# Adapter with generated weights: other tables of turns, downs, ups and stores, and the last chunks in quarters

## The edit

- The first piece of x is loaded before the last chunk of Wdd, pieces 1 to 6 one or two chunks earlier, and the last piece before the last chunk of Wdu, not behind it. TensorE turns the first two units of x ahead of the products of the last two chunks of Wdd.
- Four turns and three downs stand before the first chunk of Wdu (two and one before); unit 14 is turned before the last chunk, and only unit 15 after it.
- The last chunk of Wdd and the last of Wdu are loaded, transposed and multiplied in four quarters (Wdd: whole before; Wdu: loaded in two halves, transposed in a half and two quarters).
- Three batches, not two, have their first ups in quarters of D. 19 units of up are issued before the last chunk, as before, and now one more before the last group is turned; 33 units in all (34 before), 20 of them finished by GpSimd (21 before). Unit 15's down stands before the last five units.
- The stores of rows 4 to 7 of batch 2 and of rows 0 to 3 of batch 3 are one store of whole rows each (1 MB), where each was two stores of half the columns (512 KB); the last four rows of batch 3 are stored one row at a time (256 KB), before two at a time.
- While the chunks of Wdd run, behind its first four, TensorE repeats one or two 512-column matmuls into an unused bank after most chunks.

```diff
-EARLY = 2
+EARLY = 3
 UNITS = [(b, i, 4, q * QD, QD) for q in range(2) for b in range(EARLY) for i in range(0, I, 4)]
-UNITS += [(b, i, 2, 0, HALF) for b in range(EARLY, B) for i in range(0, I, 2)][:-2]
+UNITS += [(3, i, 2, 0, HALF) for i in range(0, 4, 2)]
 UNITS += [(b, i, 4, 2 * QD, QD) for b in range(EARLY) for i in range(0, I, 4)]
-UNITS += [(2, 0, 4, 2 * QD, QD), (2, 4, 2, 2 * QD, QD), (2, 6, 2, 2 * QD, QD)]
 UNITS += [(0, 0, 2, 3 * QD, QD), (0, 2, 2, 3 * QD, QD), (0, 4, 4, 3 * QD, QD)]
 UNITS += [(b, i, 4, 3 * QD, QD) for b in range(1, B - 1) for i in range(0, I, 4)]
-UNITS += [(B - 1, i, 2, HALF, HALF) for i in range(0, I - 4, 2)]
-UNITS += [(B - 1, i, 2, c, HALF) for i in range(I - 4, I, 2) for c in (0, HALF)]
+UNITS += [(3, 0, 4, 2 * QD, QD), (3, 0, 4, 3 * QD, QD)] + [(3, i, 1, 0, D) for i in range(4, I)]
 UP_UNITS = len(UNITS)
 BANK_COLS = 2 * HALF
-POOL_UNITS = 21
+POOL_UNITS = 20
 UP_RING = 3
 
-TURN_AT = {0: 2, 1: 3, 2: 4, 3: 5, 4: 6, 5: 7, 8: 8, 9: 9, 10: 10, 11: 11, 12: 12, 13: 13}
-DOWN_AT = {0: 1, 1: 2, 2: 3, 3: 4, 4: 5, 5: 6, 6: 7, 9: 8, 10: 9, 11: 10, 12: 11, 13: 12, 15: 13}
-LAST_DOWNS = (DOWN_UNITS - 2, DOWN_UNITS - 1)
-assert list(TURN_AT.values()) == list(range(2, LAST_DOWNS[0]))
-assert list(DOWN_AT.values()) == list(range(1, LAST_DOWNS[0]))
-UP_COUNT = {8: 1, 9: 1, 14: 2, 16: 1, 17: 1, 18: 2, 19: 1, 20: 2, 21: 1, 22: 1, 23: 1, 24: 1, 25: 1, 26: 1, 27: 1, 28: 1}
+EARLY_TURNS, EARLY_DOWNS = 4, 3
+TURN_AT = {0: 4, 1: 5, 2: 6, 3: 7, 4: 8, 5: 9, 8: 10, 9: 11, 10: 12, 12: 13, 28: 14}
+DOWN_AT = {0: 3, 1: 4, 2: 5, 3: 6, 4: 7, 5: 8, 7: 9, 8: 10, 10: 11, 11: 12, 14: 13}
+assert list(TURN_AT.values()) == list(range(EARLY_TURNS, DOWN_UNITS - 1))
+LATE = (DOWN_UNITS - 2, DOWN_UNITS - 1)
+assert list(DOWN_AT.values()) == list(range(EARLY_DOWNS, LATE[0]))
+UP_COUNT = {9: 1, 11: 1, 12: 1, 13: 1, 14: 1, 15: 1, 17: 1, 18: 1, 19: 1, 20: 1, 21: 1, 22: 1, 23: 2,
+            25: 2, 26: 1, 27: 2}
 UP_AT, UP_BEFORE_LAST = {}, 0
 for _t, _n in UP_COUNT.items():
     UP_AT[_t] = list(range(UP_BEFORE_LAST, UP_BEFORE_LAST + _n))
     UP_BEFORE_LAST += _n
...
-BANK_USE = [("x", m) for m in range(4)]
+UP_BEFORE_DOWN = {LATE[0]: POOL_UNITS + 6, LATE[1]: POOL_UNITS + 8}
+assert UP_BEFORE_LAST == POOL_UNITS - 1
+
+
+BANK_USE = [("x", m) for m in range(2 * EARLY_TURNS)]
 for _t in range(STEPS):
     if _t in TURN_AT:
         BANK_USE += [("x", 2 * TURN_AT[_t]), ("x", 2 * TURN_AT[_t] + 1)]
     BANK_USE += [("up", e) for e in UP_AT.get(_t, ())]
-BANK_USE += [("x", m) for m in range(2 * LAST_DOWNS[0], 2 * LAST_DOWNS[1] + 2)]
-BANK_USE += [("up", e) for e in range(UP_BEFORE_SUM, UP_UNITS)]
+BANK_USE += [("up", UP_BEFORE_LAST), ("x", 2 * LATE[1]), ("x", 2 * LATE[1] + 1)]
+BANK_USE += [("up", e) for e in range(POOL_UNITS, UP_UNITS)]
 USE_OF = {use: k for k, use in enumerate(BANK_USE)}
 
-X_LOAD_AT = {0: 0, 2: 1, 4: 2, 6: 3, 10: 4, 12: 5, 14: 6}
-
-
-
-STORES = [(b, slice(0, I), slice(0, HALF)) for b in range(B - 1)] + [(B - 1, slice(0, 4), slice(0, HALF))]
+X_LOAD_AT = {0: 1, 2: 2, 4: 3, 6: 4, 10: 5, 12: 6, 30: 7}
+
+
+
+STORES = [(b, slice(0, I), slice(0, HALF)) for b in range(2)] + [(2, slice(0, 4), slice(0, HALF))]
 STORES += [(0, slice(i, i + 2), slice(HALF, D)) for i in range(0, 4, 2)] + [(0, slice(4, I), slice(HALF, D))]
-STORES += [(b, slice(i, i + 4), slice(HALF, D)) for b in range(1, B - 1) for i in range(0, I, 4)]
-STORES += [(B - 1, slice(0, 4), slice(HALF, D))]
-STORES += [(B - 1, slice(i, i + 2), slice(0, D)) for i in range(4, I, 2)]
-
-
-LAST_K = [(0, K // 2), (K // 2, K * 3 // 4), (K * 3 // 4, K)]
+STORES += [(1, slice(i, i + 4), slice(HALF, D)) for i in range(0, I, 4)] + [(2, slice(0, 4), slice(HALF, D))]
+STORES += [(2, slice(4, I), slice(0, D)), (3, slice(0, 4), slice(0, D))]
+STORES += [(B - 1, slice(i, i + 1), slice(0, D)) for i in range(4, I)]
+
+
+LAST_K = [(k, k + K // 4) for k in range(0, K, K // 4)]
...
+            def load_last(chunk, slot, summed, part_loaded):
+                sp.wait_ge(chunk_summed, summed)
+                for n, (k0, k1) in enumerate(LAST_K):
+                    sp.dma_start(w[:, slot, k0 * H:k1 * H], chunk[:, k0 * H:k1 * H]
+                                 ).then_inc(part_loaded[n - 1] if n else w_loaded[slot], 16)
+
             def load_x(h):
                 b, i = X_PIECES[h]
                 sp.dma_start(xs[:, b, i], x_rows[b, :, i]).then_inc(x_loaded[h], 16)
@@ -256,10 +265,14 @@
             def turn(it):
                 for u in range(TURN_CHUNKS):
                     c = TURN_CHUNKS * it + u
+                    if isinstance(it, int) and c == CHUNKS - 1:
+                        load_x(0)
+                        load_last(wdd_chunks[c], u, c - RING_D + 1, last_loaded_d)
+                        continue
...
+            def transpose_last(slot, part_loaded):
+                for n, (k0, k1) in enumerate(LAST_K):
+                    if n:
+                        dve.wait_ge(part_loaded[n - 1], 16)
+                    transpose(slot, k0, k1)
...
-            add_bu(0)
-            add_bu(1)
+            for j in range(EARLY_TURNS):
+                add_bu(j)
...
+            def sum_last(first_turned, slot, a):
+
+                for n, (k0, k1) in enumerate(LAST_K):
+                    sum_chunk(first_turned + n, 1, slot, a, k0, k1, final=k1 == K)
+
+            def keep_busy(count):
+
+
+                for _ in range(count):
+                    nc.tensor.matmul(bank[0][:, 0:D], ident[:], base_d[:], start=True, stop=True)
...
+                    if isinstance(it, int) and c == CHUNKS - 2:
+                        turn_x_unit(0)
+                        turn_x_unit(1)
+                        turn_down_group(GROUPS - 2, 0)
...
+                    if not is_first(it) and not (isinstance(it, int) and u == LOWS):
+                        keep_busy(1 if u % LOWS == 0 else 2)
...
-            turn_x_unit(0)
+            turn(0)
+            with pe.Fori(1, TURNS - 1) as it:
+                turn(it)
+            turn(TURNS - 1)
             turn_down_group(GROUPS - 1, (GROUPS - 1) % 2)
-            turn_x_unit(1)
+            turn_x_unit(2)
             down_unit(0)
+            turn_x_unit(3)
+            down_unit(1)
+            down_unit(2)
...
-            for n, (k0, k1) in enumerate(LAST_K):
-                sum_chunk(2 * CHUNKS + n, 1, slot_u(CHUNKS - 1), acc[1], k0, k1, final=k1 == K)
-            turn_x_unit(LAST_DOWNS[0])
+            sum_last(2 * CHUNKS + len(LAST_K) - 1, slot_u(CHUNKS - 1), acc[1])
+            up_unit(UP_BEFORE_LAST)
             turn_up_group(2 * GROUPS - 1)
-            turn_x_unit(LAST_DOWNS[1])
-            for e in range(UP_BEFORE_SUM, UP_BEFORE_DOWNS[0]):
-                up_unit(e)
-            down_unit(LAST_DOWNS[0])
-            for e in range(UP_BEFORE_DOWNS[0], UP_BEFORE_DOWNS[1]):
-                up_unit(e)
-            down_unit(LAST_DOWNS[1])
-            for e in range(UP_BEFORE_DOWNS[1], UP_UNITS):
+            turn_x_unit(LATE[1])
+            first = POOL_UNITS
+            for j in LATE:
+                for e in range(first, UP_BEFORE_DOWN[j]):
+                    up_unit(e)
+                first = UP_BEFORE_DOWN[j]
+                down_unit(j)
+            for e in range(first, UP_UNITS):
```

More of the change, by code:

```diff
@@ L80 @@
     UP_BEFORE_LAST += _n
-UP_BEFORE_SUM = UP_BEFORE_LAST
-UP_BEFORE_DOWNS = (UP_BEFORE_SUM + 5, UP_BEFORE_SUM + 7)
-assert UP_BEFORE_SUM < POOL_UNITS <= UP_BEFORE_DOWNS[0]
-BANK_USE = [("x", m) for m in range(4)]
+UP_BEFORE_DOWN = {LATE[0]: POOL_UNITS + 6, LATE[1]: POOL_UNITS + 8}
+assert UP_BEFORE_LAST == POOL_UNITS - 1
+BANK_USE = [("x", m) for m in range(2 * EARLY_TURNS)]
 for _t in range(STEPS):
@@ L92, with is_first @@
     BANK_USE += [("up", e) for e in UP_AT.get(_t, ())]
-BANK_USE += [("x", m) for m in range(2 * LAST_DOWNS[0], 2 * LAST_DOWNS[1] + 2)]
-BANK_USE += [("up", e) for e in range(UP_BEFORE_SUM, UP_UNITS)]
+BANK_USE += [("up", UP_BEFORE_LAST), ("x", 2 * LATE[1]), ("x", 2 * LATE[1] + 1)]
+BANK_USE += [("up", e) for e in range(POOL_UNITS, UP_UNITS)]
 USE_OF = {use: k for k, use in enumerate(BANK_USE)}
-X_LOAD_AT = {0: 0, 2: 1, 4: 2, 6: 3, 10: 4, 12: 5, 14: 6}
-STORES = [(b, slice(0, I), slice(0, HALF)) for b in range(B - 1)] + [(B - 1, slice(0, 4), slice(0, HALF))]
+X_LOAD_AT = {0: 1, 2: 2, 4: 3, 6: 4, 10: 5, 12: 6, 30: 7}
+STORES = [(b, slice(0, I), slice(0, HALF)) for b in range(2)] + [(2, slice(0, 4), slice(0, HALF))]
 STORES += [(0, slice(i, i + 2), slice(HALF, D)) for i in range(0, 4, 2)] + [(0, slice(4, I), slice(HALF, D))]
-STORES += [(b, slice(i, i + 4), slice(HALF, D)) for b in range(1, B - 1) for i in range(0, I, 4)]
-STORES += [(B - 1, slice(0, 4), slice(HALF, D))]
-STORES += [(B - 1, slice(i, i + 2), slice(0, D)) for i in range(4, I, 2)]
-LAST_K = [(0, K // 2), (K // 2, K * 3 // 4), (K * 3 // 4, K)]
+STORES += [(1, slice(i, i + 4), slice(HALF, D)) for i in range(0, I, 4)] + [(2, slice(0, 4), slice(HALF, D))]
+STORES += [(2, slice(4, I), slice(0, D)), (3, slice(0, 4), slice(0, D))]
```

(89 more changed lines are left out.)

## The computation

```python
# x (4, 1024, 512), h_lang = cond_256 (4, 128), DELTA_SCALE = 0.1, DIM = 512, BN = 128
dWd = ((h_lang @ Wdd.T + bdd) * DELTA_SCALE).reshape(B, BN, D)   # Wdd (65536, 128)
dWu = ((h_lang @ Wdu.T + bdu) * DELTA_SCALE).reshape(B, D, BN)   # Wdu (65536, 128)
Wd_b = Wd + dWd
Wu_b = Wu + dWu
down = relu(einsum('bld,bnd->bln', x, Wd_b) + bd)
up = einsum('bln,bdn->bld', down, Wu_b) + bu
return x + up
```

## The kernel as it stood

| | before |
|---|---|
| time, median of 3 | 209.74 us (209.58 to 209.85) |
| time of the profiled execution | 209.92 us |
| span of the profile | 208.0 us |
| PE busy | 168.5 us (81%) |
| DVE busy | 154.5 us (74%) |
| ACT busy | 57.4 us (28%) |
| POOL busy | 74.1 us (36%) |
| HBM read, written | 76.55 MB, 8.39 MB |

### One profiled run, no edit

How to read it: one execution, slowest core, us unless ns; L and a number is a source line. 1 busy time by engine, 2 the same in 40 slices (tenths; PEclk the granted TensorE clock), 3 DMA queues, 4 the chain that set the end, 5 groups by cost and what they waited for, 6 DMA issues and landing times.

```text
span 208.0 us, 2975 instructions
## 1 busy us (share of the span) xinstructions
PE 168.5 (81%) x1180; PEld 102.2 (49%) x1180; DVE 154.5 (74%) x58; ACT 57.4 (28%) x104; POOL 74.1 (36%) x59
## 2 busy tenths in 40 slices
PE   1045599938494959599999999999999998899991
PEld 0010045514041414178766856687667644569990
DVE  2368999789999999947646794485999988975272
ACT  2000101411111111025444534454435452425100
POOL 2000000000000000009558726987475988569200
PEclk9999999999888878799999999999999999999999
DMA  6999999999999999999999999999999999999897
GB/s 208 438 416 435 422 435 422 428 425 432 425 432 425 435 422 435 419 427 417 435 421 427 416 436 425 411 439 425 432 422 428 428 422 416 416 382 377 295 328 282
DMA packets 14151, 85.10 MB, mean 409 GB/s; under 512 B 950, under 2 KB 8123, under 8 KB 8892
## 3 DMA queue, kind: packets, MB, share of 16 engines
q1 hardware_dynamic: 14128, 84.94, 98.8%
q10 hardware_dynamic: 12, 0.00, 0.0%
HBM read 76.55 MB, written 8.39 MB: 408 GB/s over the span
## 4 chain that ended last, share of the span: by engine, by line
DMA 48%; PE 35%; DVE 13%; SPq 2%; issue 1%; DVEq 0%
DMA w<-in_L_cond_Wdd_dram 26%; DMA w<-in_L_cond_Wdu_dram 22%; PE acc L559 14%; DVE w L327 13%; PE bank L680 9%; PE dn L656 7%; PE bank L645 4%; SPq L250 1%; PE gt L573 1%; PE gt L589 1%; PE gt L576 1%; DVE xs L369 0%; SPq L278 0%; SPq L281 0%; SPq L282 0%
## 5 line engine op out<-in xcount | busy, mean ns | idle before, releaser
L327 DVE STREAM_TRANSPOSE w<-w 128x4096 f32<-128x4096 f32 (+2 forms) x34 | 142.2, 4190 | 38.1 <-DMA w<-in_L_cond_Wdu_dram 24.4
L559 PE MATMUL acc<-w,st 128*32 128x512 f32 (+2 forms) x544 | 73.4, 666 | 32.5 <-DVE w L327 32.5
L506 POOL TENSOR_TENSOR xs<-xs,bu_all 128x1024 f32<-128x1024 f32 x16 | 37.8, 2367 | 102.7 <-PE bank L645 102.6
L559 PEld LDWEIGHTS acc<-w,st 128*32 128x32 f32 x544 | 15.9, 119 | 69.4 <-issue 37.5
L680 PE MATMUL bank<-wu_b,down 128*128 128x128 f32 (+1 forms) x208 | 31.7, 303 | 0.0
L680 PEld LDWEIGHTS bank<-wu_b,down 128*128 128x128 f32 x208 | 27.7, 191 | 7.8 <-issue 5.0
L656 PE MATMUL dn<-xt,wd_b 128*128 128x256 f32 x128 | 30.5, 382 | 0.0
L513 POOL TENSOR_TENSOR xs<-up_s,xs 128x512 f32<-128x512 f32 (+1 forms) x21 | 25.3, 1222 | 11.3 <-ACT up_s L457 11.3
L656 PEld LDWEIGHTS dn<-xt,wd_b 128*128 128x128 f32 x128 | 23.1, 190 | 3.4 <-issue 0.8
L397 ACT ACTIVATE g_rows<-acc 128x512 f32<-128x512 f32 x16 | 9.6, 598 | 39.7 <-PE acc L559 39.7
L439 ACT ACTIVATE xt<-bank 128x512 f32<-128x512 f32 x32 | 17.4, 596 | 8.5 <-PE bank L645 8.5
(11 more groups left out here) (32 smaller groups left out, 31.0 us busy)
## 6 DMA issues: line engine op xcount, KB each, us to landing
w<-in_L_cond_Wdd_dram SPq DMA_DIRECT2D x16, 2048.0 KB, 12.6
w<-in_L_cond_Wdu_dram SPq DMA_DIRECT2D x15, 2048.0 KB, 22.8
xs<-in_x_dram SPq DMA_DIRECT2D x8, 1024.0 KB, 20.9
out_dram<-xs SPq DMA_DIRECT2D x9, 512.0 KB, 4.0
out_dram<-xs SPq DMA_DIRECT2D x3, 1024.0 KB, 21.4
w<-in_L_cond_Wdu_dram SPq DMA_DIRECT2D x2, 1024.0 KB, 16.2
out_dram<-xs SPq DMA_DIRECT2D x2, 256.0 KB, 3.4
base_d<-in_L_cond_Wd_dram SPq DMA_DIRECT2D x1, 256.0 KB, 7.9
```

Source lines behind the costliest of these rows:

```text
L327: nc.vector.transpose(part, part).then_inc(w_turned, 1)
L506: nc.gpsimd.tensor_tensor(xs[:, b, i0:i0 + UNIT_I], xs[:, b, i0:i0 + UNIT_I], bu_pair, ALU.add).then_inc(bu_added, 1)
L559: last = nc.tensor.matmul(a[TILE * place:TILE * (place + 1), k0 * SIDE:k1 * SIDE] .rearrange("p (k l) -> p k l", l=SIDE), st[:, r, low * T ...
```

## Measured

Change in run time: +0.34%.

| | before | after |
|---|---|---|
| time, median of 6 | 209.80 us (209.58 to 210.01) | 210.57 us (210.45 to 210.85) |
| span of the profile | 208.0 us | 208.7 us |
| PE busy | 168.5 us | 174.6 us |
| DVE busy | 154.5 us | 154.6 us |

The ratio is 1.0034, with a 95% interval of 1.0022 to 1.0047: the changed kernel is slower by a third of a percent, 0.77 us between the medians. Now and then an execution of these kernels takes about 1 us longer than the rest; the times compared are medians. PE's extra 6 us are more than covered by the repeated matmuls (15.3 us busy, all while the chunks of Wdd run), so they are not the loss.

What follows compares the result with a forecast made beforehand. Loads were taken to bound the kernel until about 182 us, and stores, not TensorE, to set the end: 2 MB from 200.5 us, 5 us plus 2 us latency, ending at 207.5 us, 0.5 us gained. Forecast 209.2 us, range 208.3 to 210.3.

Steps and rivals of the forecast that it cites:

- Loads set the first 182 us, and the early turns and repeated matmuls don't matter there: Until about 182 us: loads bound the kernel at 429 GB/s; nothing expected from early turns, early downs or repeated matmuls.
- The last piece of x ahead of the last chunk costs nothing, as quarters catch up: Last chunk: lands 2.4 us later, hidden by transposes queued until 185.8 us; last product still ends near 186.5 us.
- TensorE ends 0.6 us earlier: TensorE's tail: a turn of 1.02 us leaves, 0.5 us is given back waiting for weights; end near 203.1 us.
- A last store half as large is worth 0.6 us: End of the stores: the last store, halved to 256 KB, was expected to be worth 0.6 us.
- The stores, not TensorE, set the end, and 0.5 us is gained: End of the kernel: stores finish at 207.5 us and set the end in place of TensorE, gaining 0.5 us.
- The sum for the end of the stores: Last stores: from near 200.5 us, 2 MB take 5 us at some 410 GB/s plus 2 us latency, ending at 207.5 us.
- Less written early, gaps in the engines already: Tail: 2.5 MB of first halves can be written early, not 3.5, with DMA already 0.81 busy; no time given.

## Looking back

### Why the prediction was wrong

The forecast was 209.2 us, half a microsecond faster; the measured time was 210.57 us, 0.77 us slower and outside the range.

**The main cause.** Two stores that used to write their left half of the columns early, rows 4 to 7 of batch 2 and 0 to 3 of batch 3, became stores of whole rows, which wait for the last columns. So 1 MB that had been given to the store queue by 184.29 us, ahead of the last columns, was given to it at 198.14 us and later. The DMA engines ran dry (0.30 busy from 190 to 192 us), then stayed full, and their traffic ended at 207.5 us and not at 206.7 us. With the halves put back alone, the changed kernel took 209.44 us and not 210.57 us; with all its stores put back, 209.59 us; with the whole rows put alone into the kernel before, that took 212.14 us and not 209.86 us. The two stores were always put back or changed together, so how the cost divides between them is open.

**Loads set the first 182 us, and the early turns and repeated matmuls don't matter there.** Right. 425 GB/s moved between 20 and 182 us, 426 before.

**The last piece of x ahead of the last chunk costs nothing, as quarters catch up.** Right within 0.14 us: the last product ended at 186.60 us, against 186.46 us. The 4.52 us of transposes that end at 185.8 us are those of the last chunk itself, begun when the chunk before was done; in the changed kernel they ended at 185.9 us. That the quarters were needed for it, no run shows.

**TensorE ends 0.6 us earlier.** Wrong: it ended 0.14 us later than before the change. The turn (1.02 us) did leave the tail, and the wait for the last weights was 0.55 us where 0.5 us had been given back. But I had taken the ups at 0.87 us for 8 matmuls throughout: the one behind the product took 1.09 us and the 40 matmuls behind the wait 4.70 us and not 4.35 us, so all ups took 11.91 us against 11.44 us. 1.02 - 0.55 - 0.47 is nothing, and VectorE's last instruction started 0.14 us later with the product. It mattered little: with 2.5 us taken out of TensorE's tail, the changed kernel gained 0.15 us.

**A last store half as large is worth 0.6 us.** Wrong. The engines were full to the end, and the bytes ahead of the last store set it. With the last four rows stored in pairs again the time was 210.66 us.

**The stores, not TensorE, set the end, and 0.5 us is gained.** The first half was right: with TensorE's tail 2.5 us shorter the changed kernel gained 0.15 us. The sum for the end of the stores, 2 MB to go at 200.5 us, 5 us of transfers at 410 GB/s and 2 us of latency, gave the last landing at 207.5 us; it was at 208.2 us. Two of its terms were wrong and in part made up for each other. There were 2.73 MB to go at 200.5 us, not 2 MB, as the first store of whole rows, issued at 198.14 us, landed only at 203.2 us; at 0.97 to 0.99 busy and 386 to 397 GB/s the traffic ended at 207.5 us, not at 205.5 us. And from there to the landing it was 0.7 us, not 2 us; that 207.5 us is both the forecast landing and the measured end of traffic is chance. The landing was then compared with 208.0 us, the whole span before. The last landing before was at 207.65 us, so 0.35 of the 0.5 us gained came from comparing two different events. The Trainium skill, "DMA: Bandwidth & Descriptors", section "Anatomy of one DMA — SWDGE (gpsimd) path", puts most of a transfer's fixed cost in the receipt after the last byte. It speaks of another way of issuing than this queue's; the trace shows a delay behind the last byte too, 0.7 us after the change and 0.9 us before it, and no run shows what share of a fixed cost that is.

**Less written early, gaps in the engines already.** This is the step that failed: I named it and gave it no price. Of the 1 MB that came late, the sum for the end of the stores held the half in the store of batch 3 and left out the half in the store of batch 2, issued at 198.14 us and still going out at 200.5 us. Before the change the engines had 0.9 us of gaps to lose; the change made them 1.6 us, in the worst place, ahead of the stretch where all that is left must go out. With the left halves stored early again, the time fell from 210.57 to 209.44 us. The same page and section say that DMA engines never wait on semaphores: a wait is held by the engine that issues. The trace shows that too: the store queue stood 6.2 us at one wait for VectorE, until 190.8 us (at most 3.6 us at one before), and the engines were 0.30 busy from 190 to 192 us.

What stays open is the 0.27 us by which the change is faster once its stores are put back (ratio 0.9988, 0.9978 to 0.9997). VectorE's last instruction starts later than before in that run (203.99 us), and its traffic ends no earlier (206.8 us), while the wait for the last landing is 2.3 us and not 2.8 us and the span ends 0.9 us behind the traffic, not 1.3 us. The end of traffic alone does not tell the time that closely. A shorter queue ahead of the last store would explain the shorter wait, but no run isolated it.

### What to carry to other kernels

- Where the tail of a kernel is a queue of stores, count the bytes that are still to go out at each moment: a store merged with a part that is ready later moves all its bytes to the later moment, however much better its form is. A dry stretch of the DMA engines ahead of a full one is lost time even if no compute engine waits for it.
- Price a new end against the same event of the kernel before: last landing with last landing, span with span. And count what is already in the queue at the start of the sum, not only what has still to be issued: 2.73 MB and not 2 MB here.
- To learn whether an engine or the store queue sets the end, shorten the engine's tail and look how much of it comes through: 0.15 of 2.5 us after the change and 1.1 of 2.5 us before it.

### What the runs showed of the hardware

- Stores of whole rows go out faster. The changed kernel, whose stores until 198 us are halves of rows (256 columns, runs of 1 KB), moved, from 192 to 198 us, 326 to 342 GB/s at a DMA share of 1.00 to 1.03; with whole rows (runs of 2 KB or more), from 200 to 206 us, it moved 386 to 397 GB/s at 0.97 to 0.99. That is a sixth more, yet over 1 MB it gives back only about 0.5 us, by an estimate from these rates (1.05 MB at the 334 GB/s of 192 to 198 us and at 397 GB/s: 3.1 and 2.6 us), less than the wait cost.
- Issuing a single-row store of 256 KB took the queue up to 1.03 us (0.33, 0.76, 1.03 and 0.65 us for the four) when the engines had been full for 10 us, and 0.33 to 0.34 us each where the left halves were stored early and the engines had a gap. A pair of rows took 0.33 us with the engines just as full. The slow issues cost no time in the end.
- TensorE's granted clock did not reach the time. Between 50 and 90 us it was 0.83 on average in the kernel before and 1.00, the upper level, in the changed one, and the DMA engines moved 426 to 433 and 419 to 431 GB/s there. TensorE was busy 28.3 of these 40 us before and 36.3 us after, with the repeated matmuls, and a matmul of a chunk's product took 786 and 598 ns.
